# A state space scan inside a vision kernel: where the chunks' initial states enter the output

**Trace summary.** How to read it: one execution, slowest core, us unless ns; L and a number is a source line. 1 busy time by engine, 2 the same in 40 slices (tenths; PEclk the granted TensorE clock), 3 DMA queues, 4 the chain that set the end, 5 groups by cost and what they waited for, 6 DMA issues and landing times.

```text
span 922.5 us, 22430 instructions
## 1 busy us (share of the span) xinstructions
PE 859.5 (93%) x8584; PEld 351.3 (38%) x8584; DVE 744.4 (81%) x1271; ACT 495.5 (54%) x767; POOL 524.2 (57%) x387
## 2 busy tenths in 40 slices
PE   5799999999999999999999998676999999999996
PEld 1234334333343343343433433232444444444442
DVE  6788888888888888888888888997677878778784
ACT  3655455454554554554545522258666666666652
POOL 2789899999999898999998954000211102111100
PEclk9999999999999999999999999979999999999997
DMA  9568979979888789798798853000000000000000
GB/s 361 170 193 244 273 222 252 281 219 252 264 238 263 240 244 269 229 253 279 222 254 257 244 125 92 0 1 0 0 12 12 13 24 12 23 12 12 24 12 36
DMA packets 49053, 141.51 MB, mean 153 GB/s; under 512 B 5440, under 2 KB 5440, under 8 KB 40768
## 3 DMA queue, kind: packets, MB, share of 16 engines
q1 hardware_dynamic: 48960, 140.17, 51.3%
HBM read 68.85 MB, written 4.19 MB: 79 GB/s over the span
## 4 chain that ended last, share of the span: by engine, by line
PE 37%; POOL 25%; issue 14%; DMA 11%; SPq 8%; DVE 4%; ACT 1%; POOLq 1%; DVEq 0%; ACTq 0%
DMA sb_arena<-x 10%; SPq L532 7%; POOL sb_prodv L589 5%; POOL sb_rows L490 5%; PE ring L1131 5%; PE ring L1101 4%; PE bank_ms L1143 3%; POOL sb_wgt L582 3%; POOL sb_score L571 3%; POOL sb_wgt L577 3%; POOL sb_rows L492 3%; POOL sb_rows L485 2%; PE qp L1086 2%; PE bank_ms L1138 2%; PE ring L900 2%
## 5 line engine op out<-in xcount | busy, mean ns | idle before, releaser
L900 PE MATMUL ring<-sb_arena,sb_wqkv 64*64 64x512 f32 x2048 | 255.1, 601 | 4.5 <-DVE sb_prodv L1303 2.9
L1272 DVE TENSOR_TENSOR sb_prodk<-ring,sb_qbuf 128x1024 f32<-128x1024 f32 x128 | 153.3, 1219 | 18.6 <-PE ring L900 15.4
L637 POOL TENSOR_TENSOR sb_parts_q<-sb_arena,sb_const 128x512 fp32r<-128x512 f32 x15 | 15.6, 1039 | 267.4 <-DVE sb_arena L1545 267.4
L485 POOL TENSOR_TENSOR sb_rows<-sb_arena 128x2048 f32<-128x2048 f32 x31 | 141.7, 4571 | 29.1 <-DMA sb_arena<-x 28.9
L1303 DVE TENSOR_TENSOR sb_prodv<-ring,sb_wbc 128x1024 f32<-128x1024 f32 x128 | 150.9, 1201 | 2.1 <-issue 2.1
L681 ACT ACTIVATE sb_xsq<-sb_arena 128x2048 f32<-128x2048 f32 x64 | 118.4, 1896 | 3.7 <-DMA sb_arena<-x 3.7
L939 PEld LDWEIGHTS qp<-sb_prodv,sb_tok_w 64*64 64x64 f32 x3072 | 89.0, 133 | 69.8 <-POOL sb_prodv L589 34.4
L939 PE MATMUL qp<-sb_prodv,sb_tok_w 64*64 64x128 f32 x3072 | 101.8, 271 | 10.2 <-POOL sb_prodv L589 9.6
L900 PEld LDWEIGHTS ring<-sb_arena,sb_wqkv 64*64 64x64 f32 x2048 | 65.7, 132 | 118.0 <-issue 93.9
L589 POOL TENSOR_TENSOR sb_prodv<-sb_prodv 128x256 f32<-128x256 f32 x128 | 93.0, 738 | 11.2 <-DVE sb_prodv L1303 11.2
L652 ACT ACTIVATE sb_means<-sb_sum 128x256 f32<-128x256 f32 x32 | 13.3, 416 | 117.8 <-POOL sb_sum L495 115.8
(11 more groups left out here) (244 smaller groups left out, 1487.2 us busy)
## 6 DMA issues: line engine op xcount, KB each, us to landing
sb_arena<-x SPq DMA_DIRECT2D x64, 1024.0 KB, 8.8
sb_wbc<-sb_wgt SPq DMA_DIRECT2D x256, 256.0 KB, 4.9
out<-sb_arena SPq DMA_DIRECT2D x16, 256.0 KB, 2.0
sb_rest_w<-rest_w SPq DMA_DIRECT2D x1, 918.5 KB, 22.4
sb_const<-const SPq DMA_DIRECT2D x1, 264.5 KB, 3.3
sb_tok_w<-tok_w SPq DMA_DIRECT2D x1, 260.5 KB, 2.9
sb_const<-const SPq DMA_DIRECT2D x1, 256.0 KB, 23.5
```

The source lines that it names most:

```text
L485: eng.tensor_tensor(rows[:, :, :, :], pix[:, :, 0:8], pix[:, :, 8:16], ALU.add).then_inc(sum8_ready, 1)
L900: mm = pe.matmul(ring[slot][C * half:C * half + C, i, :], image_block(w, i), x[C * i:C * i + C, m, half, c], start=True, stop=True)
L1272: dve.tensor_tensor(by_pixel(prodk[:, c]), by_pixel(ring[c % 2][:, :, :]), q[:, :, None, :].to_broadcast([P, 2, N_PIX, G32]), ALU.mult).th ...
```

**Old kernel.**

| what | us |
|---|---|
| median of three runs | 922.05 |
| the profiled execution: its own time | 924.28 |
| its span in the trace | 922.5 |
| busy: TensorE matmul, VectorE, GpSimd, ScalarE | 859.5, 744.4, 524.2, 495.5 |
| half 0: scan over, velocity taken (VectorE) | ends at 583.08 |
| half 0: `carry_from`, `carry_to` among the scan of half 1 | 583.25 to 603.78 |
| TensorE idle ahead of its first product with `v_share` | 12.15 |
| granted TensorE clock, 600 to 610 us | 0.50 |
| gelu of half 0 (ScalarE, eight pieces) | 611.62 to 622.58 |
| gelu of half 1 | 629.62 to 636.32 |

**Reference program.**

```python
s = 1.0 / (1.0 + dt * dt * a)                    # dt = 1/N, a diagonal
Bu = u @ W_B.T + b_B
def step(carry, f):                              # scan over the 256 tokens
    x, z = carry
    x_new = s * x - dt * s * a * z + fx          # fx = dt * s * Bu
    z_new = dt * s * x + s * z + fz              # fz = dt^2 * s * Bu
    return (x_new, z_new), z_new
g = gelu(y @ W_C.T + b_C + u @ W_D.T + b_D)      # y: all z_new
out = g * sigmoid(g) + u
h = layernorm(h + out)                           # then a mixture of experts on h
```

**Modification.** The doubling carry (`carry_jump`) now serves both halves: half 0's runs straight after its scan, and the scan of half 1 after it; `carry_from` and `carry_to` go. `fix_z`, `fix_v` and `v_share` go too. In their place 32 matrices, W_C scaled for each of the 16 steps and both states, are made by ScalarE in step 30 of the tokenizer (`scale_out`), and TensorE takes the initial states through them (`from_before`): 128 matmuls of 64x64 by 128 columns in each half. `drive` and the product with W_C (`local`) run on 64x64 tiles instead of block-diagonal 128x128 matrices. A PSUM bank now holds four steps of one image block instead of two of both.

```diff
+            def scale_out():
+
+                act.wait_ge(rest_in, 16)
                 act.wait_ge(coefs, N_COEFS)
+                act.wait_ge(values_mm, NC * (UNITS - 2))
+                for o, dst in enumerate((out_z, out_v)):
+                    for j in range(L):
+                        act.activation(dst[:, j], out_mat, ACT.Copy, scale=cz[:, j + 1, o:o + 1]).then_inc(scaled_out, 1)
...
+                if nxt and not nxt2:
+                    scale_out()
...
-            act.wait_ge(carry_step[0], 4 * NCK - 2)
-            for j in range(L):
-                act.activation(v_share[:, at(j)], vin[:, 0:HS], ACT.Copy, scale=cz[:, j + 1, 1:2]).then_inc(v_share_ready, 1)
...
+                for s in range(2):
+                    for i in range(2):
+                        mm = pe.matmul(drive_bank(h, b, i)[C * s:C * s + C, :], image_block(wssm[:, 0, :], i),
+                                       tokens_at(h, b, STEPS)[C * i:C * i + C, :, s * Q:(s + 1) * Q], start=True, stop=True)
+                mm.then_inc(drive_mm, 1)
...
+            def local(h, b):
+
+                pe.wait_ge(scan_step[h], min(2 * (STEPS * b + STEPS - 1), 2 * L - 3))
+                for i in range(2):
+                    for s in range(2):
+                        pe.matmul(banks[2 * b + s][C * i:C * i + C, :], image_block(wssm[:, 1, :], s),
+                                  block_of(z[h], b, i)[C * s:C * s + C], start=False, stop=False, skip_group_check=True)
+
+            def from_before(h, b):
+
+                pe.wait_ge(scaled_out, 2 * L)
+                pe.wait_ge(carry_step[h], carried)
+                for j in range(STEPS):
+                    for o, (mat, state) in enumerate(((out_z, zin), (out_v, vin))):
+                        for i in range(2):
+                            for s in range(2):
+                                rows_of = slice(C * s, C * s + C)
+                                mm = pe.matmul(banks[2 * b + s][C * i:C * i + C, j * Q:(j + 1) * Q], mat[rows_of, STEPS * b + j, :],
+                                               state[rows_of, h * HS + i * Q:h * HS + (i + 1) * Q],
+                                               start=False, stop=(o == 1), skip_group_check=True)
+                mm.then_inc(mixed_mm, 1)
+
+            for b in reversed(range(N_BLOCK)):
+                for s in range(2):
+                    direct(0, b, s)
             for h in range(2):
...
+                for b in range(N_BLOCK):
+                    if h == 1:
+                        for s in range(2):
+                            direct(1, b, s)
+                for b in range(N_BLOCK):
+                    local(h, b)
+                for b in range(N_BLOCK):
+                    from_before(h, b)
...
             scan_last(0)
+            carry(0)
             for j in range(1, L):
-                carry_from(0, j - 1)
                 scan_ahead(1, j)
-                carry_to(0, j - 1)
                 scan_on(1, j)
             scan_last(1)
-            for j in range(L):
-                fix_z(0, j)
...
-            for j in range(L):
-                fix_z(1, j)
-                if j > 0:
-                    fix_v(1, j - 1)
-            fix_v(1, L - 1)
+            carry(1)
             residual(0)
             residual(1)
```

More of the change, by code:

```diff
@@ L55 @@
 T_RAW, T_PROJ, T_VEC, T_END = 0, 384, 512, 512 + N_VEC
-R_SSM, R_EW1, R_SW1, R_B3, R_SW2, R_GW, R_SW3, R_EW2, R_EW3, R_GB, R_EB, R_END = (
-    0, 384, 896, 1088, 1216, 1344, 1376, 1440, 1696, 1824, 1828, 1837)
+R_SSM, R_EW1, R_SW1, R_B3, R_SW2, R_GW, R_SW3, R_EW2, R_EW3, R_GB, R_EB, R_CC, R_END = (
+    0, 384, 896, 1088, 1216, 1344, 1376, 1440, 1696, 1824, 1828, 1837, 1901)
 H_B3, H_SEL, H_ONES, H_END = 0, P, 5 * P, 6 * P
@@ L68 @@
 N_PIECE = HP // CH
+Q = HS // 2
+N_BLOCK, STEPS = 4, L // 4
 STORE = 16
@@ L175, in build @@
         gbias = rest_w[:, R_GB:R_EB]
-        ebias = rest_w[:, R_EB:R_END]
+        ebias = rest_w[:, R_EB:R_CC]
+        out_mat = rest_w[:, R_CC:R_END]
         def vec(n):
@@ L252, in build @@
         far_step = sem("far_step")
-        v_share_ready = sem("v_share_ready")
-        chunk_fixed = [sem(f"chunk_fixed{h}") for h in range(2)]
+        scaled_out = sem("scaled_out")
         mixed_mm = sem("mixed_mm")
@@ L320, in pipeline, with drive_bank @@
                 step(n, n % NF)
-        drive_banks = (bank_sq, bank_ms)
+        def drive_bank(h, b, i):
+            return banks[6 - 2 * h * b + i]
+        carried = 2 + 6 * 4
         mix = arena[:, HP:]
@@ L357, in build @@
         z = (arena[:, 0:HP], wbc[:, :, :, :].rearrange("p c b n -> p (c b n)"))
-        v_share = prodk[:, :, :, :].rearrange("p c b n -> p (c b n)")
+        out_z = arena[:, HP:HP + L * C].rearrange("p (j n) -> p j n", j=L)
+        out_v = arena[:, HP + L * C:HP + 2 * L * C].rearrange("p (j n) -> p j n", j=L)
         vel = xsq[:, 0:CH]
@@ L364, in build @@
         vin = xsq[:, 3 * CH:4 * CH]
-        ctmp = xsq[:, 4 * CH:4 * CH + 2 * PAIRS]
         def at(j):
@@ L377, in tokens_at, with block_of, by_step @@
             return hT[:, :].rearrange("p (j n) -> p j n", j=L)[:, n * steps:(n + 1) * steps, h * HS:(h + 1) * HS]
+        def block_of(a, b, s):
+            return a.rearrange("p (j n) -> p j n", j=L)[:, STEPS * b:STEPS * (b + 1), s * Q:(s + 1) * Q]
+        def by_step(bank):
+            return bank.rearrange("p (j n) -> p j n", j=STEPS)
         def tokens_in(i):
@@ L503, in in_order @@
             return a.rearrange("p (f a k) -> p a f k", a=2, f=2)
-        def fixed(h, j):
-            return j + 1 if h == 0 else min(2 * j + 3, 2 * L)
         block = ctx.enter_context(nc.Block())
@@ L718, in _, with forcing @@
             query(1, 1)
-            def forcing(h, pieces=range(N_PIECE)):
+            def scale_out():
+                act.wait_ge(rest_in, 16)
                 act.wait_ge(coefs, N_COEFS)
[L723 to L726, removed]
+                act.wait_ge(values_mm, NC * (UNITS - 2))
+                for o, dst in enumerate((out_z, out_v)):
+                    for j in range(L):
+                        act.activation(dst[:, j], out_mat, ACT.Copy, scale=cz[:, j + 1, o:o + 1]).then_inc(scaled_out, 1)
+            def forcing(h):
+                act.wait_ge(coefs, N_COEFS)
+                for b in range(N_BLOCK):
+                    act.wait_ge(drive_mm, N_BLOCK * h + b + 1)
+                    for i in range(2):
+                        act.activation(block_of(z[h], b, i), by_step(drive_bank(h, b, i)), ACT.Identity,
+                                       scale=sv[:, SV_F:SV_F + 1], bias=sv[:, SV_FB:SV_FB + 1]).then_inc(force_ready, 1)
             def step(n, m):
@@ L756, in norm_sq @@
                 act.activation(sq3, bank_cen[:, :], ACT.Square).then_inc(centred_squared, 1)
-            act.wait_ge(carry_step[0], 4 * NCK - 2)
-            for j in range(L):
-                act.activation(v_share[:, at(j)], vin[:, 0:HS], ACT.Copy, scale=cz[:, j + 1, 1:2]).then_inc(v_share_ready, 1)
             for h in range(2):
                 act.preload_act_table(ACT.Gelu)
[L764 to L767, removed]
+                for b in range(N_BLOCK):
+                    act.wait_ge(mixed_mm, N_BLOCK * h + b + 1)
+                    for s in range(2):
+                        act.activation(block_of(z[h], b, s), by_step(banks[2 * b + s]), ACT.Gelu,
+                                       bias=sv[:, SV_CD:SV_CD + 1]).then_inc(gelu_ready, 1)
                 act.preload_act_table(ACT.Silu)
@@ L942, in project, with drive @@
                     mm.then_inc(projected_mm, 1)
[L944 to L949, removed]
+            def drive(h, b):
+                if h == 0:
+                    pe.wait_ge(force_ready, 2 * b)
+                else:
+                    pe.wait_ge(force_ready, 2 * N_BLOCK)
+                    pe.wait_ge(values_weighted, NC * UNITS)
+                    pe.wait_ge(tokens_ready, UNITS)
+                for s in range(2):
[3 more added lines that the diff above has]
+                mm.then_inc(drive_mm, 1)
             pe.wait_ge(weights_scaled, 4)
@@ L990, in step @@
                     pe.wait_ge(variance_ready, UNITS)
-                    drive(0, range(0, 1))
+                    pe.wait_ge(scores_scaled, UNITS)
+                    drive(0, 0)
                 values(n, m, 2)
@@ L997, in last_step @@
             def last_step(n, m):
-                pe.wait_ge(scores_scaled, UNITS)
-                drive(0, range(1, 3))
+                drive(0, 1)
                 values(n, m, 0)
@@ L1003, in last_step @@
                 values(n, m, 1)
-                drive(0, range(3, 4))
+                drive(0, 2)
                 values(n, m, 2)
                 values(n, m, 3)
-                drive(0, range(4, 6))
+                drive(0, 3)
                 for part in range(N_SUM // N_PART):
                     project(n, part)
-                drive(0, range(6, N_PIECE))
             for n in range(UNITS - 1):
```

(55 more changed lines are left out.)

**Estimate beforehand.** The prediction took VectorE as the bound, its second carry done at 610.3 us; TensorE's 8 us of states and two gelus then end at about 620. Against 636.3 that gains 16 us, giving 906 us, 80% range 902 to 912.

**Effect.** New time over old: 0.9841, so faster.

The changed kernel takes 906.14 us (median of four runs, 904.6 to 908.93) against 920.95 us for the kernel before in the same session (919.56 to 923.01). The ratio is 0.9841, with a 95% interval of 0.9806 to 0.9876: faster by 14.8 us, or 1.6%. The profiled executions have spans of 903.1 us and 922.5 us.

What follows compares the result with a forecast made beforehand.

Steps and rivals of the forecast that it cites:

- VectorE's sum: From half 0's scan end to the second carry on VectorE: 583.1 + 6.5 + 14.2 + 6.5 = 610.3 us.
- The small matmuls: TensorE taking in each half's states: 256 instructions at 0.030 us, 7.6 us, say 8 a half.
- The route to slower: Small matmuls not overlapping across tiles, each paying its 0.133 us weight load: 34 us a half, ending near 957; slower 0.03.
- A falling clock: TensorE's clock falling in the small matmuls would cost a few more microseconds; no chance of its own given.
- The scaled matrices in ScalarE's gap: 32 small ScalarE operations before the tokenizer's last exponential: 7 to 8 us in a 9.07 us gap, losing at most 1-2.
- There VectorE is the bound: Between the tokenizer and half 1's gelu, VectorE sets the time, working without a gap from 583.1 to 630 us.
- TensorE's slack: TensorE finishes half 1's W_D u (6.9 us) and local product (4) at 609, just before the carry at 610.3.
- Nothing behind it changes: After half 1's gelu the last stage stays the same, so the path gains 636.3 - 620 = 16 us.

**Why the prediction was right, and where it was not.**

**The main cause.** The end of the state space stage (the gelu of half 1) moved from 636.3 to 618.6 us, 17.7 us, because two chains that ended close together were both shortened. TensorE's chain had stood behind the serial carry of half 0, whose states came at 603.8 and now come at 589.4. VectorE's corrections, which ended at 630.1, are gone, since the states enter through TensorE. Shortening one chain alone gains little, because the other then sets the end:

| end of the gelu of half 1, us | corrections on VectorE | states through small matmuls |
|---|---|---|
| half 0's carry chunk after chunk | 636.3 | 631.0 |
| half 0's carry by doubling | 634.7 | 618.6 |
| the same, half 0's corrections ahead of the scan of half 1 | 631.7 | - |

The two single steps gain 1.6 and 5.4 us, together 7.0, and both at once 17.7. With doubling alone TensorE waited 10.89 us for corrections behind the next scan. With these corrections moved ahead of that scan TensorE was fed from 592.87 on, yet gained only 4.6, because half 1 still waited for VectorE's corrections of half 1, up to 629.7. With the small matmuls but half 0's carry chunk after chunk TensorE waited 11.27 us for the states. Only with both changes is TensorE fed early and is nothing left for VectorE to correct. The clock is a smaller part: of the kernel before, the first four products behind the wait took 6.6 us at a clock of mostly 0.50, where four at 1.00 take 3.4. The right column also has `drive` and the local product on 64x64 tiles, which is a part of the gain by itself: with the local product issued twice, which takes as long as it did without tiles (7 us a half), the gelu ended at 623.3. In the medians the square reads 922.0, 919.4, 919.4 and 906.1 us (the last from an earlier session whose kernel before took 920.95).

**VectorE's sum: right.** From the lengths of the scan and of two doubling carries it forecast the second carry done at 610.3; measured 609.8.

**The small matmuls: right in kind, a little too dear.** Forecast 8 us a half from a row of other small matmuls (0.030 us an instruction); measured 7.1 (0.0277). That, and the carry 0.5 us early, is why the gelu ended at 618.6 and not 620. The page "TensorEngine Tiling (Array Packing)" of the Trainium skill, section "Key Properties", says that different tiles can load weights and multiply in parallel. The trace agrees: a weight load of 0.133 us and an instruction of 0.27 us belong to each, and one starts every 0.0277 us. The route to slower, weight loads of 0.133 us paid one after another (34 us a half), did not come.

**A falling clock: it did not come.** A few microseconds were named as the price if the clock fell in the small matmuls. The changed kernel was granted 1.00 from 590 to 620. With half 0's carry put back to chunk after chunk TensorE idled 11.27 us ahead of them, the clock was 0.67 from 600 to 610, and the first 128 small instructions took 5.2 us instead of 3.5.

**The scaled matrices in ScalarE's gap: right.** 7 to 8 us in 9.07 us were forecast; 7.73 us were measured, and the exponential behind them did not move (553.26 and 553.24).

**"There VectorE is the bound": wrong for the kernel before.** The prediction named VectorE as the bound of the whole stage because it worked without a gap from 583.1 to 630. Up to the end of the serial carry at 603.8 that holds. Behind it VectorE's corrections ended at 630.1, while TensorE worked without a wait from 604.8 to 635.6 and came to the last product, for which it needs the last corrections, only at 634.6. The step didn't harm the time, since the sum started from the measured end at 636.3 and built the new path from the start of the stage, with both engines. It would have misled about the parts. By it, taking the corrections off VectorE alone would have brought nearly all, as the second carry is then done at 610.5; it brought 5.4 us at the gelu. Doubling with half 0's corrections moved ahead takes hardly any work off VectorE (its corrections end at 629.7 instead of 630.1) and would have brought next to nothing; it brought 4.6. An engine busy without a gap is not yet the bound; it is the bound if another engine waits for its last result.

**TensorE's slack.** The forecast had TensorE reach half 1's states at 609, a microsecond before VectorE; measured 608.4, a slack of 1.66 us. With the local product issued twice, which costs 3.5 us more a half, the gelu ended 4.7 us later, near 2 * 3.5 - 1.7 = 5.3.

**17.7 in the trace, 14.8 in the medians.** The forecast of 906 met the median of 906.14, but not each part of it, and the hit to 0.1 us is luck. It came from 16 us off a median of 922.05; measured were 14.8 off 920.95, and 17.7 at the gelu. "Nothing behind it changes" did not hold in the two traces either: their spans differ by 19.4 us, 17.7 up to the gelu and 1.7 behind it. From the gelu to the first store of the output the changed kernel took 0.7 us more, and from the first store to the last 2.4 less, where the trace of the kernel before has a fall of the clock (shown under "What the runs showed of the hardware"). The profiled execution of before took 924.28 us, 3.3 over its median, and that of after 904.89, 1.3 under. How the 2.9 us between the stage's 17.7 and the medians' 14.8 divide, one trace of each can't place, and it stays open.

**What to carry to other kernels.**

When two chains end close together, shortening one gains only up to the end of the other (4.6 and 5.4 us of 17.7), so a change to each may look not worth while when it is measured apart. When a serial result feeds another engine, having it early is worth little (1.6 us) until it is also usable early. A correction that is linear in a small state can go through the matmul that consumes the data anyway, by scaling the weights once ahead of time in a gap of an idle engine, if the small matmuls run side by side on tiles. Then look for the next engine's slack (here 1.66 us): it says how much more either side can give.

**What the runs showed of the hardware.**

The clock at the very end differed between traces in the same code. Busy time by window in the last iteration of the last stage, and the same eight instructions of TensorE in it, before and then after:

```profile
910.00:915.00 5.00, 5.00 (x13) 1.24 (x12) 2.70 (x5) 0.51 (x2) 0.00 (x0) 0.52 0.13 51
```

```profile
911.86 3.34 PE L1143 MATMUL bank_ms<-sb_arena,sb_rest_w 128*64 128x512 f32 x8
```

```profile
892.00:897.00 5.00, 3.52 (x16) 1.42 (x16) 3.99 (x7) 0.51 (x2) 0.00 (x0) 1.00 0.01 3
```

```profile
893.05 2.12 PE L1188 MATMUL bank_ms<-sb_arena,sb_rest_w 128*64 128x512 f32 x8
```

In the three microseconds ahead of the fall TensorE had been busy for 1.52 us before (905 to 908) and for 1.51 us in the same instructions after (888 to 891); then the clock was granted at 0.50 from 908 on in one and stayed at 1.00 in the other. From the first store of the output to the last took 231.6 us before and 229.2 after, 231.5 in the kernel with the new matmuls and the carry chunk after chunk, 230.0 with the local product issued twice, and 229.2 in both kernels with doubling and corrections: up to 2.4 us that no edit explains, as that stage is the same in all. These are traces of different kernels. One kernel by itself varies too: of ten executions of the one with the doubling alone, seven with a mean granted clock of 0.985 to 0.990 took 918.98 to 920.34 us, and three at 0.979 took 920.76, 923.58 and 923.71; where in them the clock fell was not traced. The Trainium skill, page "TensorE: Matmul & The Clock Gate", Part 1 on the clock gate, says of the warm-up at the start of a kernel that "it's run-variable"; the rows here are of a kernel's end, where the clock differed as well. A single profile can therefore be off by as much as a small change is worth.
